# Expert rows added to x in SBUF by accumulating transfers instead of by VectorE

**Trace summary.** The page is one execution under the profiler, slowest core; times in us unless marked ns, Lnnn a source line. Parts: engine busy times, 40 slices in busy tenths (PEclk is TensorE's granted clock), DMA queues, the critical chain, the costliest instruction groups (busy, mean ns, idle before and its releaser), DMA issues.

```text
span 720.3 us, 10821 instructions
## 1 busy us (share of the span) xinstructions
PE 511.7 (71%) x3468; PEld 392.3 (54%) x3475; DVE 462.5 (64%) x1679; ACT 362.6 (50%) x584; POOL 379.7 (53%) x483
## 2 busy tenths in 40 slices
PE   1657777772069999944789888888863079999940
PEld 1425454441059999943446565655533069999940
DVE  7788888854425445434899999999834425445415
ACT  2456666642026546512888788778722026546510
POOL 5223777767627777650122064456564627677650
PEclk9966777775569999985899999999985569999985
DMA  7993101111123433422101011000010123433319
GB/s 198 419 427 145 35 31 35 34 32 38 47 57 100 140 102 112 127 70 86 30 30 30 1 57 42 24 31 24 27 39 26 43 57 101 138 107 108 97 46 344
DMA packets 33629, 65.51 MB, mean 91 GB/s; under 512 B 7592, under 2 KB 17072, under 8 KB 31536
## 3 DMA queue, kind: packets, MB, share of 16 engines
q1 hardware_dynamic: 22672, 39.22, 15.8%
q0 software_dynamic: 10912, 25.74, 11.4%
HBM read 28.45 MB, written 36.49 MB: 90 GB/s over the span
## 4 chain that ended last, share of the span: by engine, by line
PE 50%; DVE 21%; issue 9%; POOL 8%; ACT 7%; DMA 4%; SPq 1%; POOLq 0%; DVEq 0%
PE TB L1455 21%; POOL xs_dram L489 5%; PE F L1446 4%; PE F L1448 4%; PE F L1447 4%; PE TA L1441 3%; DVE pair L1265 2%; PE TA L1662 2%; PE F L1605 2%; PE TB L1695 1%; DVE x_all L1279 1%; PE TA L1632 1%; ACT hid L649 1%; DVE x_all L1295 1%; DVE stats_a L1231 1%
## 5 line engine op out<-in xcount | busy, mean ns | idle before, releaser
L546 POOL DMA_INDIRECT y_dram<-pair,scatter_idx x128 | 125.2, 978 | 59.9 <-issue 39.1
L1455 PE MATMUL TB<-ew,hid 128*128 128x128 f32 x1024 | 119.6, 275 | 0.0
L1455 PEld LDWEIGHTS TB<-ew,hid 128*128 128x128 f32 x1024 | 116.9, 192 | 0.4 <-ACT hid L685 0.4
L685 ACT ACTIVATE hid<-F 128x1024 f32<-128x1024 f32 x64 | 65.6, 1025 | 88.9 <-PE F L1448 88.9
L818 DVE CAST xt_part<-TA 128x512 fp32r<-128x512 f32 x32 | 22.1, 691 | 106.1 <-PE TA L1441 106.1
L489 POOL DMA_INDIRECT xs_dram<-features,slot_idx x64 | 63.2, 987 | 22.5 <-issue 22.5
L489 POOL DMA_INDIRECT xs_dram<-row_buf,slot_idx x64 | 63.7, 995 | 20.9 <-issue 20.9
L1446 PE MATMUL F<-xt_part,ew_part 128*128 128x512 f32 x128 | 54.8, 428 | 3.0 <-DVE xt_part L819 3.0
L1448 PE MATMUL F<-xt_part,ew_part 128*128 128x512 f32 x128 | 52.0, 407 | 0.0
L1447 PE MATMUL F<-xt_part,ew_part 128*128 128x512 f32 x128 | 51.4, 402 | 0.0
L1441 PE MATMUL TA<-ident,pair 128*128 128x128 f32 x128 | 20.4, 284 | 43.0 <-DMA pair<-xs_dram,gather_all 43.0
(11 more groups left out here) (310 smaller groups left out, 1257.7 us busy)
## 6 DMA issues: line engine op xcount, KB each, us to landing
xs_dram<-features SPq DMA_DIRECT2D x16, 1056.0 KB, 23.7
ew<-in_L_ffn_W SPq DMA_DIRECT2D x32, 256.0 KB, 3.3
y_in<-y_dram SPq DMA_DIRECT2D x16, 256.0 KB, 2.9
features<-y_dram SPq DMA_DIRECT2D x16, 256.0 KB, 5.5
x_all<-in_L_attn_a_x SPq DMA_DIRECT2D x8, 256.0 KB, 5.7
y_dram<-pair,scatter_idx POOLq DMA_INDIRECT x128, 2.2
out_dram<-x_all SPq DMA_DIRECT2D x8, 256.0 KB, 5.8
xs_dram<-features,slot_idx POOLq DMA_INDIRECT x64, 2.3
```

Source lines behind the costliest of these rows:

```text
L546: g.indirect_dma_start(y_dram[:, :], bass.IndirectOffsetOnAxis(scatter_idx[s][:, t:t + 1], 0), expert_out[s][:, t, :], None).then_inc(scat ...
L685: a(hid[s][:, 2 * half:2 * half + 2, :], F[:, 2 * half:2 * half + 2, :], ACT.Gelu).then_inc(eh_ready, 1)
L1455: ins = mm(dst[:, t * P:(t + 1) * P], hidden(c, t), w(c), start=(t == 0 and c == 0 and not onto), stop=(t == GT - 1 and c == 3))
```

**Timings so far.**

| | us |
|---|---|
| median of 3 runs (717.84 to 719.48) | 718.86 |
| profiled execution | 722.07 |
| its span | 720.3 |

**Task.**

```python
x = L0_attn_a_x                                  # (8, 512, 128)
x = x + attn_a(_layernorm(x), ...)
x = x + ffn(_layernorm(x), Wr, W1, W2)           # <- this sum
x = x + attn_b(_layernorm(x), wq, wk, wv, wo, rf)
x = x + ffn(_layernorm(x), Wr, W1, W2)

def ffn(x, Wr, W1, W2):                          # top 2 of 8 experts
    topk_vals, topk_idx = top_k(xf @ Wr.T, 2)
    w = softmax(topk_vals)
    ...                                          # pairs sorted by expert, cut into 8 equal chunks
    h = gelu(einsum('ecd,edf->ecf', chunks, W1))
    eo = einsum('ecf,efd->ecd', h, W2).reshape(S, Ds)
    return zeros.at[rev].add(eo * sw[:, None])   # each token gets two rows
```

**Change tried.** For group 0 all stays as it was: SyncE loads its rows and VectorE adds them. For groups 1 to 7 GpSimd issues, for each slot, a transfer from `y_dram` that adds the rows to `x_all` in SBUF. The first slot's transfer of group n+3 and the second slot's of group n+2 are issued in pass n, behind the root of the head and ahead of the sends; the second waits until the first has landed. Those of groups 1 and 2 are issued in pass -1, after all scatters have landed. VectorE then waits for the landing of a group's second transfer at the place where the second addition stood. `y_in` is now one buffer.

```diff
-            for b in range(NG):
-                if b > 1:
-                    sp.wait_ge(S["y_used"], b - 1)
-                for s in range(SLOTS):
-                    sp.dma_start(y_in[b % 2][:, s, :, :], rows(y_dram, b * GT + s * NT)).then_inc(y_in_loaded[b % 2], 16)
+            for s in range(SLOTS):
+                sp.dma_start(y_in[:, s, :, :], rows(y_dram, s * NT)).then_inc(y_in_loaded, 16)
...
+            def add_rows(b, s):
+
+                if s == 1:
+                    pool.wait_ge(y_added[0][b % 2], 16 * (b // 2 + b % 2))
+                pool.sem_inc(pool_held, 1)
+                g.dma_start(x_all[:, tiles_at(b), :], rows(y_dram, b * GT + s * NT), accum_op=ALU.add).then_inc(y_added[s][b % 2], 16)
+
             def attention_step(b, head, feat, tail, late):
...
+                if n < 0:
+                    for s in range(2):
+                        pool.wait_ge(scattered[s], 16 * GT * (NB // 2))
+                    pool.wait_ge(x_kept, NG)
+                    add_rows(1, 0)
+                    add_rows(2, 0)
                 if head:
                     inverse_root_of("h", b.plus(1))
+                if n + 3 < NG:
+                    if n >= 0:
+                        add_rows(n + 3, 0)
+                if n + 2 < NG:
+                    add_rows(n + 2, 1)
                 if sent >= 0:
                     for s in range(SLOTS):
                         send_group(sent, s)
...
                     x_h = x_all[:, h.tile():h.tile() + GT, :]
+                    if h.off > 0:
+                        if s == 1:
+                            dve.wait_ge(y_added[1][h.q], 16 * (h.off // 2 + h.q))
+                        return None
                     if s == 0:
-                        dve.wait_ge(y_in_loaded[h.q], h.turns(16 * SLOTS))
+                        dve.wait_ge(y_in_loaded, 16 * SLOTS)
                     else:
                         step.after(tok)
-                    ins = v.tensor_tensor(x_h, x_h, y_in[h.q][:, s, :, :], ALU.add)
+                    ins = v.tensor_tensor(x_h, x_h, y_in[:, s, :, :], ALU.add)
                     if s == 1:
                         ins.then_inc(S["y_used"], 1)
-                        dve.wait_ge(S["y_used"], h.n())
+                        dve.wait_ge(S["y_used"], 1)
                         return None
                     return MARK(ins)
```

More of the change, by code:

```diff
@@ L208, in build @@
         scatter_idx = two("scatter_idx", [P, GT], I32)
-        y_in = two("y_in", [P, SLOTS, GT, C])
+        y_in = sb("y_in", [P, SLOTS, GT, C])
         eq = sb("eq", [P, NE, NT])
@@ L341, in build @@
         y_loaded = [sem(f"y_loaded{b}") for b in range(NG)]
-        y_in_loaded = [sem(f"y_in_loaded{q}") for q in range(2)]
+        y_in_loaded = sem("y_in_loaded")
+        y_added = [[sem(f"y_added{s}{q}") for q in range(2)] for s in range(SLOTS)]
         meta_ready, tanh_ready, weight_free = sem("meta_ready"), sem("tanh_ready"), sem("weight_free")
@@ L595, in send_group @@
                     write_rows(slot_idx[b % 2][:, s, :], t, row_buf[b % 3][:, t, :], xs_written[b % 2])
+            def add_rows(b, s):
[3 more added lines that the diff above has]
+                g.dma_start(x_all[:, tiles_at(b), :], rows(y_dram, b * GT + s * NT), accum_op=ALU.add).then_inc(y_added[s][b % 2], 16)
             def attention_step(b, head, feat, tail, late):
                 sent = b.off - 3
+                n = b.off
                 if late:
```

**Effect.** Change in run time: -0.41%.

The changed kernel takes 715.79 us (median of 8 runs, 713.45 to 717.9) against 718.38 us before (717.72 to 719.83): a ratio of 0.9959, 95% interval 0.9944 to 0.9974. The profiled execution took 717.9 us, the slowest of the eight; its span is 716.2 us.

The account below looks back on a forecast made before the run. The prediction took VectorE to be the limit in the attention passes. From 718.9 us it took 4.5 for five passes and 0.5 for two others, and added 0.6 of costs: 714.5 us, range 710 to 719.

Parts of the forecast that it names:

- VectorE is the limit, and its additions lie on the path: Attention passes: VectorE busy 23.58 of 25.00 us; two additions, 0.60 us each, on the chain in passes preparing groups 2 to 6.
- 0.9 us a pass, from two waits for VectorE: Attention passes: of 1.36 us removed, about 0.8 before ScalarE's sine and most of the rest at VectorE's split; 4.5 for five.
- The pass that prepares the last group: Pass preparing group 7: runs, like pass 0, on ScalarE and TensorE; the two give 0.5 us together.
- GpSimd's price: Attention passes: up to two more transfers on GpSimd, 1.3 us each with idle time before the roots; costs 0.3 us in all.
- The strongest way to a loss that was named: GpSimd takes 3 us or more per transfer's descriptors, some roots come 2 us late; about 722 us; chance of slower 0.12.
- The first transfers beside group 0's load: First two transfers share the DMA engines with group 0's load, 2.98 us on the chain; costs 0.3 us.

**Why the forecast had the right side and range, and which of its steps missed.**

The main cause of the measured 2.6 us (718.38 to 715.79 us): two additions less on VectorE make an attention pass 1.3 to 1.8 us shorter, 22.9 instead of 24.1 to 24.8 us, and TensorE's clock, which falls in some passes, gives about half of that back. The forecast was 714.5 us, range 710 to 719.

- **VectorE is the limit, and its additions lie on the path.** This held. With the additions put back beside the new transfers the kernel took 719.78 us, where the kernel before took 719.5 us in the same session, and each pass took 24.5 us again.

- **0.9 us a pass, from two waits for VectorE.** The forecast named ScalarE's wait of 0.76 us ahead of a sine and VectorE's split of the rows, which began 1.1 us late. The mechanism held, but the size was too small. Both waits went: the sine follows the one before it without a gap, and the split begins 0.29 us after its input. Up to the long product of values and features nothing changed (13.48 us from the output product before, 429.95 to 443.43, and 13.47 after, 403.02 to 416.49), because ScalarE's row of the norm, two table loads and the sines fill that part, and the long product waits for the sine that ended at 443.33. Everything was gained behind it: 11.01 us before (443.43 to 454.44), and 9.44 us with the clock held up (415.41 to 424.85). That is 1.6 us, nearly the sum of the two waits, where 0.9 had been taken. Over five passes, from the first output product to the sixth, it is 122.45 us before and 115.15 with the clock held up, 1.46 us a pass.

- **The pass that prepares the last group.** The forecast put it on ScalarE and TensorE and gave it and pass 0 0.5 us together. This step failed. It took 24.78 us before and 22.95 after, 1.8 us less. The chain of waits had led through TensorE only because the clock fell there in that execution (the long product took 5.29 us); with the wait filled and the product at 3.66 us, the kernel before still took 24.78 us for this pass, and its chain led through VectorE's additions. Pass 0 and all up to the first output product gave 0.36 us (58.04 to 57.68).

- **The granted clock.** The forecast left it out, and it is the term that most changed the sum. In the changed kernel's trace the clock fell to 0.50 at the start of the long product in three passes, after a wait of 1.47 us, and the 64 products took 5.3 us instead of 3.7. With five small products put into that wait the long product took 3.71 us in each of those passes, the attention went from 216.26 to 212.68 us and the kernel to 712.28 us, a ratio of 0.9909 where the plain change has 0.9959. In the kernel before the same filling did nothing (720.19 against 719.5 us): the pass with the fall took 24.78 us with it and without it, because VectorE was later than TensorE anyway. The change used that slack up, for two of the three falls. The third, 1.7 us (20.23 to 21.93), came in the pass with the last long product, in which no rows are added and VectorE is the limit in neither kernel (busy 17.9 us); with the additions put back on VectorE a fall there cost 1.6 us as well. That the kernel before was spared one there is no effect of slack.

- **Why the clock falls in some passes and not in others** is not settled. The wait is there in both kernels and nearly equal in passes 2 to 7 (1.35 to 1.47 us), while the traces, one execution each, show one fall before and three after. Nor does the same wait always do the same: in pass 0 the kernel before and the same kernel with the later waits filled run the same instructions and wait 1.52 us, and the product took 5.01 us in one execution, at clock 0.50, and 3.66 us in the other, at 1.00. The Trainium skill (TensorE: Matmul & The Clock Gate, Part 1) says that activity is judged in windows that run freely, without regard to where the kernel is; by that, the same wait can bring a fall in one pass and none in the next. The trace agrees so far: behind the same wait of 1.47 us the product took 5.37 us at 416.49 and 3.69 us at 489.00. That the changed kernel has more falls because its passes line up with those windows in another way, or because TensorE's waits are now gathered in one place, was not tried, and how many falls a typical execution has is not known.

- **GpSimd's price.** Forecast: 1.3 us for each issue and 0.3 us of time in all. Measured: 0.98 us (median) plus 0.3 us of issue, and with the clock held up the attention was 0.30 us longer with the transfers than without any. This step held, if narrowly: in one pass of the changed kernel GpSimd went from its last send, which ended at 454.84, straight into the root at 454.90, and the way from the output product to the long product took 14.07 us there (450.42 to 464.49), against 13.56 in the same pass before. The strongest way to a loss that was named, 3 us or more to write one transfer's descriptors, did not come.

- **The first transfers beside group 0's load.** Forecast 0.3 us. The load took 2.98 us in both kernels, so it cost nothing.

- **The sum.** Five passes at 0.9 us were to give 4.5 us. The five passes named above took 118.25 us after the change (380.30 to 498.55), 4.20 us less: 7.30 us gained at full clock and 3.1 us given back by two falls. The third fall took another 1.70 us. The start of the attention gave 0.36 and its end 0.13 us, which makes the 2.99 us of the whole attention (219.25 to 216.26). Forecast was a net loss of 4.4 us of kernel time and measured one of 2.6 us; with the clock held up it would have been about 7 us (712.28 against 719.5 us). So the time lies within the range by two errors of opposite sign: the gain of a pass was put too low, and the clock was left out. That is luck.

**What to carry to other kernels.**

When the engine that sets the pace is relieved, the next one loses the slack in which it hid its own slow stretches: compare its granted clock before and after, pass by pass, and not only its busy time. Look at the waits of 1 to 2 us ahead of long products; a few throwaway products in such a wait bought 3.6 us in this kernel, and nothing in the one whose limit was still VectorE. Two waits for the same busy engine, one behind the other in a pass, can both be gained: here 0.76 and 1.1 us became 1.6 us. And a chain of waits that leads through TensorE where its clock fell says nothing of the executions in which it does not fall: look at the granted clock before a pass is put down to TensorE.

**What the runs showed of the hardware that was not expected.**

An accumulating transfer of 256 KB from DRAM into SBUF takes GpSimd hardly longer to issue than an indirect one of 64 KB (median 0.98 against 0.96 us). The changed kernel's DMA issues, with the median time to landing, and then the row of its line:

```profile
x_all<-y_dram POOLq DMA_DIRECT2D x14, 256.0 KB, 4.6
y_dram<-pair,scatter_idx POOLq DMA_INDIRECT x128, 2.2
```

```profile
L600 POOL DMA_DIRECT2D x_all<-y_dram x14: 889/981/1362, 322.8 to 464.9; - x14
...
DMA to landing us min/median/max: 4.0/4.6/5.6
```

It lands in 4.6 us, where SyncE's plain load of the same rows landed in 2.9 us. An estimate by the Trainium skill (DMA: Bandwidth & Descriptors, "Anatomy of one DMA — SWDGE (gpsimd) path"), 2.0 us plus the bytes over 436 GB/s, is 2.6 us; here the measured 4.0 to 5.6 us of the accumulating transfer decide. The time is harmless: each transfer is issued in a pass ahead of the one that uses its rows, and in the trace no engine waits for it. The transfers also seem to keep the DMA engines longer: moving fourteen transfers added 3.5 points to the share of q0 (11.4 to 14.9%) and took 1.6 from that of q1 (15.8 to 14.2%), about twice the time for the same bytes.

GpSimd's own products became faster as VectorE worked less. The groups of GpSimd in the attention, before:

```profile
L603 POOL TENSOR_TENSOR pair<-hid,order_key 128x512 f32<-128x512 f32 x8 | 11.7, 1458 | 48.1 <-ACT order_key L726 48.1
L607 POOL COPY pair<-order_key 128x512 f32<-128x512 f32 x8 | 7.6, 955 | 0.0
```

And after:

```profile
L609 POOL TENSOR_TENSOR pair<-hid,order_key 128x512 f32<-128x512 f32 x8 | 9.6, 1198 | 45.6 <-ACT order_key L743 45.6
L613 POOL COPY pair<-order_key 128x512 f32<-128x512 f32 x8 | 4.8, 604 | 0.0
```

The mean of the product fell from 1458 to 1198 ns and that of the copy from 955 to 604 ns. In the kernel before, the product at 438.54 ran beside VectorE's second addition and its magnitude (L823), which took 1.46 us there instead of 0.69; in the changed kernel the magnitude comes earlier and ends before most of the product. The runs tell the additions from the transfers: with the additions put back beside the transfers the two means were 1384 and 953 ns, and with neither additions nor transfers 1187 and 609 ns. So it is VectorE's additions, and the work that they delay, that slow GpSimd, and not the transfers. Which of VectorE's instructions does it was not tried.
